# Weight preparation: transposes through DRAM and the DMA replaced by transposes on TensorE

### Which function is being tuned?

```python
def _L0_ffn_ref(x, w_gate, w_up, w_down):      # w_gate, w_up: [3072, 1024] int32; w_down: [1024, 3072] int32
    wg = w_gate.astype(x.dtype) * SCALE        # SCALE = 1 / 127
    wu = w_up.astype(x.dtype) * SCALE
    wd = w_down.astype(x.dtype) * SCALE
    gate = jnp.einsum('bsd,hd->bsh', x, wg)
    up = jnp.einsum('bsd,hd->bsh', x, wu)
    h = jax.nn.silu(gate) * up
    return jnp.einsum('bsh,dh->bsd', h, wd)

x = x + 0.5 * _L0_ffn_ref(_layernorm(x), w_gate, w_up, w_down)
x = x + _L0_attn_ref(_layernorm(x), ...)
x = x + 0.5 * _L0_ffn_ref(_layernorm(x), w_gate, w_up, w_down)
```

### What was edited?

`prep_w` no longer writes bf16 copies to DRAM and no longer transposes by DMA. Each scaled chunk stays in SBUF; TensorE transposes it against the identity in groups of up to eight 128x128 tiles into one of two PSUM banks, VectorE copies a bank to a new SBUF buffer `pp_wo`, and GpSimd's queue stores the transposed chunk straight to wgT, wuT or wdT. The contiguous runs of that store in DRAM are 128 bf16 elements (256 bytes); in the kernel before they were 512 bytes for wgT and wuT and 2048 bytes for wdT. The loads, the scaling and the other phases are unchanged.

```diff
--- before.py
+++ after.py
@@ -927,14 +927,17 @@
         with (
             nc.sbuf_tensor("pp_ws", [128, 4 * HID], I32) as pws,
             nc.sbuf_tensor("pp_wb", [128, 4 * HID], BF16) as pwb,
-            nc.sbuf_tensor("pp_wt", [128, 4 * HID], BF16) as pwt,
+            nc.sbuf_tensor("pp_wo", [128, 4 * HID], BF16) as pwo,
         ):
             conv = {}
+            evac = {}
             stor = {}
-            lastw = {}
+            tps = {}
             ci = 0
-            for (wsrc, wdst, nch, cw) in ((wg_d, wg16, 24, D), (wu_d, wu16, 24, D),
-                                          (wd_d, wd16, 8, HID)):
+            bank = [0]
+            for (wsrc, wdstT, nch, cw) in ((wg_d, wgT, 24, D), (wu_d, wuT, 24, D),
+                                           (wd_d, wdT, 8, HID)):
+                ntile = cw // 128
                 for ch in range(nch):
                     sl = ci % 4
                     t_l = php.op("sync", lambda e, s=wsrc, c=ch, sl=sl, cw=cw: e.dma_start(
@@ -944,36 +947,48 @@
                     conv[ci] = php.op("vector", lambda e, sl=sl, cw=cw: e.tensor_scalar_mul(
                         pwb[:, sl * HID: sl * HID + cw],
                         pws[:, sl * HID: sl * HID + cw], QS),
-                        deps=[t_l, stor.get(ci - 4)], inc="ev")
-                    stor[ci] = php.op("gpsimd", lambda e, d=wdst, c=ch, sl=sl, cw=cw: e.dma_start(
-                        d.ap()[c * 128:(c + 1) * 128, :],
-                        pwb[:, sl * HID: sl * HID + cw]),
-                        deps=[conv[ci]], inc=php.st(f"pb{sl}"), n=16)
+                        deps=[t_l, tps.get(ci - 4)], inc="ev")
+                    nround = (ntile + 7) // 8
+                    for rd in range(nround):
+                        t0, t1 = rd * 8, min(ntile, rd * 8 + 8)
+                        bk = bank[0] % 2
+                        bank[0] += 1
+                        tview = PS0[:, bk * 512:(bk + 1) * 512].bitcast(BF16)
+
+                        def tp_fn(e, sl=sl, t0=t0, t1=t1, tview=tview):
+                            for dc in range(t0, t1):
+                                inst = e.transpose(
+                                    tview[:, (dc - t0) * 128:(dc - t0 + 1) * 128],
+                                    pwb[:, sl * HID + dc * 128: sl * HID + (dc + 1) * 128],
+                                    ident[:])
+                            return inst
+
+                        t_tp = php.op("tensor", tp_fn,
+                                      deps=[conv[ci], evac.get(bank[0] - 3)],
+                                      inc="mm")
+                        tps[ci] = t_tp
+                        t_e = php.op("vector", lambda e, sl=sl, t0=t0, t1=t1, tview=tview: e.tensor_copy(
+                            pwo[:, sl * HID + t0 * 128: sl * HID + t1 * 128],
+                            tview[:, 0:(t1 - t0) * 128]),
+                            deps=[t_tp, stor.get(ci - 4)], inc="ev")
+                        evac[(ci, rd)] = t_e
+                        evac[bank[0] - 1] = t_e
+                    if cw == D:
+                        def st_ap(c):
+                            return bass.AP(
+                                wdstT, (c // 2) * 262144 + (c % 2) * 128,
+                                [[256, 128], [32768, 8], [1, 128]])
+                        out_ap = st_ap(ch)
+                    else:
+                        out_ap = bass.AP(
+                            wdT, ch * 128, [[1024, 128], [131072, 24], [1, 128]])
+                    edeps = [evac[(ci, rd)] for rd in range(nround)]
+                    stor[ci] = php.op("gpsimd", lambda e, sl=sl, cw=cw, out_ap=out_ap: e.dma_start(
+                        out_ap,
+                        pwo[:, sl * HID: sl * HID + cw].rearrange(
+                            "p (a h) -> p a h", a=cw // 128)),
+                        deps=edeps, inc=php.st(f"pb{sl}"), n=16)
                     ci += 1
-                lastw[len(lastw)] = [stor[ci - 1 - k] for k in range(min(4, nch))]
-            tlast = {}
-            for wi, (wsrc16, wdstT) in enumerate(((wg16, wgT), (wu16, wuT))):
-                for dc in range(8):
-                    sl = dc % 4
-                    t_t = php.op("scalar", lambda e, s=wsrc16, dc=dc, sl=sl: e.dma_start(
-                        pwt[:, sl * HID:(sl + 1) * HID],
-                        s.ap()[:, dc * 128:(dc + 1) * 128], transpose=True),
-                        deps=[tlast.get(sl)] + lastw[wi], inc=php.sd(f"pt{sl}"), n=16)
-                    tlast[sl] = php.op("gpsimd", lambda e, d=wdstT, dc=dc, sl=sl: e.dma_start(
-                        d.ap().rearrange("(a b p h) -> b p a h", a=12, b=8, p=128)[dc],
-                        pwt[:, sl * HID:(sl + 1) * HID].rearrange(
-                            "p (a h) -> p a h", a=12)),
-                        deps=[t_t], inc=php.st(f"pp{sl}"), n=16)
-            for hc in range(24):
-                sl = hc % 4
-                t_t = php.op("scalar", lambda e, hc=hc, sl=sl: e.dma_start(
-                    pwt[:, sl * HID: sl * HID + D],
-                    wd16.ap()[:, hc * 128:(hc + 1) * 128], transpose=True),
-                    deps=[tlast.get(sl)] + lastw[2], inc=php.sd(f"pt{sl}"), n=16)
-                tlast[sl] = php.op("gpsimd", lambda e, hc=hc, sl=sl: e.dma_start(
-                    wdT.ap()[hc * 128:(hc + 1) * 128, :],
-                    pwt[:, sl * HID: sl * HID + D]),
-                    deps=[t_t], inc=php.st(f"pp{sl}"), n=16)
             flush(php)
             php.run()
     for s in range(NSEQ):
```

### What did one profiled run look like?

How to read it: one execution, slowest core, us unless ns; L and a number is a source line. 1 busy time by engine, 2 the same in 40 slices (tenths; PEclk the granted TensorE clock), 3 DMA queues, 4 the chain that set the end, 5 groups by cost and what they waited for, 6 DMA issues and landing times. The chain is left out here.

```text
span 4620.0 us, 56331 instructions; the slowest of 8 cores (4562.1 to 4620.0 us)
## 1 busy us (share of the span) xinstructions
PE 3355.0 (73%) x22214; PEld 1583.6 (34%) x22214; DVE 1000.4 (22%) x1614; ACT 1423.7 (31%) x1704; POOL 144.5 (3%) x307
## 2 busy tenths in 40 slices
PE   0000897986786677589798797995786776579799
PEld 0000443432333344344343343442333443334344
DVE  1100212113341111121211312113332111131211
ACT  0000111101008999711110211101007999721110
POOL 1011000000000000000000000001000000000000
PEclk9999998997888999889899898997888999889899
DMA  8999232214000111123221332214000111033221
GB/s 227 170 239 224 67 119 82 73 42 96 28 19 1 38 38 38 51 78 118 83 73 51 86 119 82 80 40 100 28 17 2 38 38 38 31 89 119 82 79 41
DMA packets 344401, 353.90 MB, mean 77 GB/s; under 512 B 84552, under 2 KB 281160, under 8 KB 343120
## 3 DMA queue, kind: packets, MB, share of 16 engines
q1 hardware_dynamic: 238160, 230.74, 17.1%
q0 software_dynamic: 30976, 100.68, 6.9%
q10 hardware_dynamic: 75008, 18.88, 4.1%
HBM read 255.89 MB, written 88.08 MB: 74 GB/s over the span
## 5 line engine op out<-in xcount | busy, mean ns | idle before, releaser
L902 ACT ACTIVATE att_eS<-PS,cb 128x1024 bf16<-128x1024 f32 x1024 | 1032.7, 1223 | 11.5 <-PE PS L888 11.1
L888 PE MATMUL PS<-Q,K 64*128 64x512 bf16 x2048 | 423.8, 404 | 306.5 <-ACT att_eS L902 295.4
L390 PE MATMUL PS<-ident,a1s_xntm 128*128 128x128 bf16 x256 | 32.4, 306 | 550.3 <-DVE a1s_xntm L377 550.3
L438 PE MATMUL PS<-a1s_xnfm,a1s_wslg 128*128 128x512 bf16 x1536 | 368.4, 383 | 0.0
L438 PE MATMUL PS<-cs_xnfm,cs_wslg 128*128 128x512 bf16 x1536 | 367.1, 382 | 0.0
L819 PE MATMUL PS<-V,att_eS 128*128 128x65 bf16 x8192 | 357.1, 199 | 10.4 <-DVE att_x2b L851 10.2
L444 PE MATMUL PS<-a1s_xnfm,a1s_wslu 128*128 128x512 bf16 x1536 | 363.3, 379 | 0.0
L444 PE MATMUL PS<-cs_xnfm,cs_wslu 128*128 128x512 bf16 x1536 | 362.9, 379 | 0.0
L819 PEld LDWEIGHTS PS<-V,att_eS 128*128 128x128 bf16 x8192 | 295.5, 101 | 134.0 <-issue 134.0
L482 PE MATMUL PS<-a1s_wdsb,a1s_hsb 128*128 128x512 bf16 x1536 | 333.8, 380 | 7.7 <-DVE a1s_hsb L461 7.7
L482 PE MATMUL PS<-cs_wdsb,cs_hsb 128*128 128x512 bf16 x1536 | 332.2, 379 | 7.5 <-DVE cs_hsb L461 7.5
(11 more groups left out here) (109 smaller groups left out, 2049.2 us busy)
## 6 DMA issues: line engine op xcount, KB each, us to landing
a1s_wslg<-wgT SPq DMA_DIRECT2D x48, 512.0 KB, 4.1
a1s_wslu<-wuT SPq DMA_DIRECT2D x48, 512.0 KB, 5.4
cs_wslg<-wgT SPq DMA_DIRECT2D x48, 512.0 KB, 4.1
cs_wslu<-wuT SPq DMA_DIRECT2D x48, 512.0 KB, 5.4
a1s_xst<-L_attn_x SPq DMA_DIRECT2D x32, 512.0 KB, 6.5
x1s<-a1s_xo POOLq DMA_DIRECT2D x32, 512.0 KB, 4.7
a2s_xst<-x1s SPq DMA_DIRECT2D x32, 512.0 KB, 3.4
att_x1q<-x1s SPq DMA_DIRECT2D x8, 2048.0 KB
```

The source lines that it names most:

```text
L390: inst = e.transpose(tview[:, dc * 128:(dc + 1) * 128], xntm[:, (tt % 2) * 1024 + dc * 128: (tt % 2) * 1024 + (dc + 1) * 128], ident[:])
L438: e.matmul(gview, lg, rhs, start=(dc == 0), stop=(dc == 7))
L888: inst = e.matmul(PS0[:, pp + par * 512: pp + (par + 1) * 512], K_sb[64 * par:64 * par + 64, hp * 2048 + r * 128: hp * 2048 + (r + 1) * 12 ...
L902: "scalar", lambda e, hp=hp, r=r, buf=buf, pp=pp: e.activation(expS[:, buf + r * 1024: buf + (r + 1) * 1024], PS0[:, pp:pp + 1024], AF.Exp ...
```

### How fast was the old version?

| | before |
|---|---|
| time, median of 2 runs | 4725.04 us (4611.49 and 4838.59) |
| time of the profiled execution | 4621.53 us |
| its span on the slowest core | 4620.0 us |
| TensorE busy | 3355.0 us (73%) |
| ScalarE busy | 1423.7 us (31%) |
| VectorE busy | 1000.4 us (22%) |
| 16 DMA engines, mean over the span | 77 GB/s |
| the same from 0 to 520 us | 198 GB/s |
| TensorE busy from 40 to 440 us | 0.00 us |
| VectorE busy from 40 to 440 us | 42.65 us (sum of its ten 40 us slices) |

### What was predicted before the run?

DMA engines bound preparation: work falls from 431 to about 129 (loads) + 137 (stores) = 266 us. With 15 us for uncovered stores, preparation shrinks by about 150 us, taking 4611 to 4460 us, range 4395 to 4570.

### Did it help?

Run time went down by 4.7%.

The changed kernel takes 4399.9 to 4402.0 us (a third execution 4406.3), against 4611.5 to 4625.1 us before: ratio 0.9527, 95% interval 0.9499 to 0.9556. The median of 4725 us in the table of before holds executions in which one die of the chip ran at a lower clock; the comparison leaves such executions out on both sides.

A forecast was written before the change was run, and what follows sets the result against it.

The forecast's parts named there:

- Preparation stands alone, and what it loses the kernel gains: Weight preparation before the first layer's loads at 445.5 us: shrinks by about 150 us, while the phases behind keep their time.
- Removed: 192 us of transposing transfers and 55 us of copies: Preparation's DMA work: the change removes the transposing queue, 192 us, and the bf16 copies, half of GpSimd's bytes, 55 us.
- The 256-byte stores at 30 ns a piece, 137 us: Preparation's 73,728 transposed store pieces: each costs what a 512-byte store piece did, 30 ns, so the stores take 137 us.
- the bottom of the stated bounds: Preparation's 256-byte stores: priced by bytes alone they stay at 55 us; at the transposing queue's 41 ns, 189 us.
- The Trainium skill's page "DMA: Bandwidth & Descriptors" (Specifications): Preparation's short stores: transfers under 512 bytes cause a read-modify-write, though no row of the earlier profile shows one.
- The chain scale, transpose, copy as a floor of 72 x 2.69 = 194 us, mostly hidden beneath the transfers: VectorE and TensorE in preparation: 72 rounds at the first layer's 2.69 us make 194 us, mostly hidden but a floor.
- Some 15 us for stores that four buffers don't cover: Preparation's transposed stores: some 15 us added for those that four buffers leave uncovered.
- The way to a slower kernel, short writes at 90 ns a piece that crowd the memory: Preparation's stores from eight cores: 415 us, DMA work 544 us, kernel about 4725 us; chance of slower 0.07.

### Why was the prediction right in direction and 60 us short?

The time fell from 4611 to 4625 us down to 4400 to 4402 us. From a base of 4611 us 4460 was forecast, range 4395 to 4570: the result lies inside, 5 us from the fast end. **The main cause of the gain is DMA work that is no longer done while nothing else can run: preparation's DMA work fell from 431 to 185 us, and preparation ended 209 us earlier on the mean of the 8 cores.** DMA work is the time that the packets of preparation's queues took, as time of all 16 engines; it is read on the slowest core, and so is the length beside it, from the first load at 20 us. The runs between the two kernels divide the 209 us by step, in this order:

| kernel | preparation ends (mean core) | length (slowest core) | DMA work (slowest core) |
|---|---|---|---|
| before | 423.2 us | 426 us | 431 us |
| before, transposing reads as plain reads | 355.7 us | 345 us | 329 us |
| TensorE transposes, copies to DRAM still written | 271.5 us | 250 us | 244 us |
| changed kernel | 214.0 us | 197 us | 185 us |
| changed kernel, half the loads of two matrices | 215.5 us | 197 us | 166 us |
| the same, with the copy out of PSUM on ScalarE | 184.9 us | 169 us | 159 us |

Transposing by DMA cost 67.5 us beyond the reading of the same pieces. Reading the copies back, with its waits for whole matrices, cost another 84.2 us against transposes on TensorE (the stores that follow changed with it and were not tried apart), and writing the copies 57.5 us. In the first four rows length and DMA work go together (before, shares of queues that run at once add up to a little more than the time). In the fifth they part.

- **Preparation stands alone, and what it loses the kernel gains: right.** The rest of the span is 4169.4 us before and 4169.0 us after on the mean core. The kernel's time gained some 10 us more than that mean: the ends of preparation, spread over 44 us before, now lie within 4.3 us, so the slowest core's came 229 us earlier (445.5 to 216.5 us), and its phases behind took 9 us longer.
- **Removed: 192 us of transposing transfers and 55 us of copies: right.** The copies, put back alone, added 59 us of DMA work and 57.5 us to preparation, and the kernel took 4462 to 4470 us.
- **The 256-byte stores at 30 ns a piece, 137 us: this step failed.** It let a piece half as long cost what a 512-byte piece costs. Measured: 12.0 ns, 55 us, the bottom of the stated bounds. The GpSimd queue paid by the byte: 28.3% of 196 us for 18.88 MB is 2.9 us per MB, and before, with pieces of 512 bytes and more, 21.2% of 520 us for 37.75 MB is also 2.9. Here 82 us of forecast DMA work did not exist. The profile before already had two signs of it. The stretch from which the 30 ns came (280 to 350 us) carried 6.57 MB of stores in 1748 packets, 3.8 KB each, so a packet already held about seven of the 512-byte pieces; the 256-byte pieces went in packets of 3.4 KB, which fits an equal price per byte, though no run tries the packet size alone. And in that stretch the transposing queue ran beside the stores, with shares that add up to 107.5%; at 2.9 us per MB a 512-byte piece costs 24 ns and not 30 (the transposing queue's packets, MB and share there):

```profile
q10 hardware_dynamic: 25464, 6.45, 73.4%
```
- **The Trainium skill's page "DMA: Bandwidth & Descriptors" (Specifications) puts line rate at 512 bytes and up, with a read-modify-write below.** The traces show no such cost here: all eight cores stored 256-byte pieces at once at the price per byte of longer ones, 2.9 us per MB.
- **The chain scale, transpose, copy as a floor of 72 x 2.69 = 194 us, mostly hidden beneath the transfers: near in size, wrong in place.** On the slowest core the 72 rounds took 180 us (26.1 to 205.9 us): 2.64 us a round for w_gate and w_up, 2.17 for w_down, where one scaling serves three rounds. That preparation from its first load also lasts 194 us on the mean core is luck: 6 us of the first load and 11 us of the last store's landing fill the gap. With DMA work at 185 us the chain was no longer hidden. For w_gate and w_up, its first 127 us, it set the pace: with half of their loads left out the DMA share fell from 0.96 to 0.76 and preparation did not end earlier (215.5 against 214.0 us). For w_down, its last 52 us, the DMA engines were full too (share 1.00 from 160 to 200 us), VectorE waited 5.9 us for the loads of w_down, and no run parts the two limits there. So DMA work came out 81 us below forecast, and the end only 59 us earlier than forecast. With the stores at 55 us the same sum would have rested on its floor of 194 us: 4611 - (431 - 194 - 15) = 4389 us, an estimate 11 us from what was measured.
- **Some 15 us for stores that four buffers don't cover: not between the chunks.** VectorE waited 1.8 us for a store. The uncovered store is the last one: 10 us pass from its issue (206.5 us) to the first layer's first load (216.5 us).
- **The way to a slower kernel, short writes at 90 ns a piece that crowd the memory: did not happen;** the price was 12 ns. (Its 4725 us leaves out the 15 us that the 4460 counts.)

### What carries over to other kernels?

Price a short transfer from its direction and queue, not from any short transfer in the trace: here 256-byte pieces cost 12 ns stored through GpSimd's queue, some 13 to a packet, 20 ns read through ScalarE's, one to a packet, and 41 ns read with a transposition. Which of direction, queue and packing makes the difference of the first two was not tried, so look at the bytes per packet as well. When a change takes work from the limit, put the next limit beside it with its own number; here it stood in the prediction, 194 us, and was close to the answer. An engine that goes through its instructions in order, and both feeds and drains another one, adds the waits of both to every round: here 2.63 us, of which VectorE worked 1.37. With half the loads of two matrices left out, so that DMA had room, moving the drain from VectorE to idle ScalarE ended preparation 31 us earlier.

### What did the runs show that was not expected?

A transposing DMA slows its neighbours. From 90 to 190 us of the kernel before, while the transposes of w_gate ran beside the loads and stores of w_up (queues, then issues with KB each and median us to landing):

```profile
q10 hardware_dynamic: 10209, 2.59, 75.3%
q1 hardware_dynamic: 2266, 8.23, 32.3%
...
pp_ws<-L_ffn_w_up SPq DMA_DIRECT2D x17, 512.0 KB, 28.4
wu<-pp_wb POOLq DMA_DIRECT2D x17, 256.0 KB, 28.1
```

A transposing piece took 118 ns here (75.3% of 100 us times 16, for 10209), and loads of 512 KB landed after 28.4 us. Over all 24 loads of w_up the median was 22.3 us; with the transposition alone taken out it was 9.6 us, and in the changed kernel 6.1 us. The plain reads that took the transposes' place gave way to their neighbours: in the same 100 us they took 5.8% of the engines and moved 1.33 MB instead of 2.59.

The granted clock of TensorE differed too, on some cores. Windows of 10 us (PE, PEld, DVE, ACT and POOL busy, granted clock, DMA share, GB/s) on the slowest core of the changed kernel, then at the same place of the first layer in the kernel before:

```profile
220.00:230.00 10.00, 0.00 (x0) 0.00 (x0) 5.30 (x7) 6.94 (x13) 0.00 (x0) 0.50 1.03 329
240.00:250.00 10.00, 3.71 (x31) 2.72 (x28) 5.43 (x8) 0.00 (x0) 0.00 (x0) 0.50 0.00 0
260.00:270.00 10.00, 10.00 (x48) 4.51 (x46) 1.71 (x3) 3.08 (x4) 0.00 (x0) 1.00 0.00 0
```

```profile
450.00:460.00 10.00, 0.00 (x0) 0.00 (x0) 6.46 (x8) 8.01 (x15) 0.00 (x0) 1.00 1.02 355
470.00:480.00 10.00, 3.95 (x32) 3.10 (x32) 5.14 (x8) 0.00 (x0) 0.00 (x0) 1.00 0.00 0
490.00:500.00 10.00, 10.00 (x48) 4.53 (x47) 2.08 (x3) 3.07 (x4) 0.00 (x0) 1.00 0.00 0
```

After 180 us in which TensorE was about 40% busy with transposes, the records of this core show half the clock (1.2 of 2.4 GHz) until the first layer's matmuls run without a gap; before, where TensorE had done next to nothing until then, all eight cores show the full clock there. But the transposes alone don't decide it: cores 1, 2, 3, 4 and 6 of the changed kernel fall to half between 180 and 210 us, and cores 0, 5 and 7, with the same work, stay at the full clock. What parts them is not known. The time shows no cost: 31 matmuls against 32 in the same 10 us, and behind preparation the five cores took 4168.4 us on the mean, the three 4169.8.
